# Feed-forward rounds: the first sum's aggregate, norm and deviation each moved ahead of a neighbour

**Profiler page.** How to read it: one execution, slowest core, us unless ns; L and a number is a source line. 1 busy time by engine, 2 the same in 40 slices (tenths; PEclk the granted TensorE clock), 3 DMA queues, 4 the chain that set the end, 5 groups by cost and what they waited for, 6 DMA issues and landing times. The chain is left out here.

```text
span 683.4 us, 12763 instructions; the slowest of 8 cores (678.8 to 683.4 us)
## 1 busy us (share of the span) xinstructions
PE 595.5 (87%) x4079; PEld 466.4 (68%) x4079; DVE 526.7 (77%) x1490; ACT 379.0 (55%) x733; POOL 463.1 (68%) x563
## 2 busy tenths in 40 slices
PE   5999999999998799999999999779899877827577
PEld 5765556565664587788887788678889877405567
DVE  3777877777764788888888888958988854589964
ACT  4575576676753465665656655547777742123331
POOL 3357666767543889999999999843887532357770
PEclk9899999999999999999999999989999999555556
DMA  7300000000002101110430111000000000000000
GB/s 216 87 2 1 2 0 2 2 0 1 2 0 66 33 31 32 35 60 33 85 118 33 62 33 32 1 1 1 1 1 1 1 2 1 0 1 1 5 5 9
DMA packets 12577, 17.12 MB, mean 25 GB/s; under 512 B 2096, under 2 KB 9184, under 8 KB 12384
## 3 DMA queue, kind: packets, MB, share of 16 engines
q1 hardware_dynamic: 12512, 16.32, 8.2%
HBM read 15.92 MB, written 0.33 MB: 24 GB/s over the span
## 5 line engine op out<-in xcount | busy, mean ns | idle before, releaser
L1027 POOL TENSOR_TENSOR qry_weigh<-qry_qf,qry_ksb 128x512 f32<-128x512 f32 x64 | 97.8, 1528 | 6.3 <-DMA qry_ksb<-ks_rows 6.1
L1076 ACT ACTIVATE qry_qf<-qry_qf 128x512 f32<-128x512 f32 x64 | 40.2, 628 | 94.0 <-DVE qry_qf L961 94.0
L523 POOL TENSOR_TENSOR key_half<-key_sq 128x256 f32<-128x256 f32 x64 | 46.8, 731 | 59.5 <-ACT key_sq L761 59.5
L1186 PEld LDWEIGHTS mid_O<-w_G,qry_qnT 128*128 128x128 f32 x512 | 62.8, 194 | 4.8 <-ACT qry_qnT L1100 1.9
L1186 PE MATMUL mid_O<-w_G,qry_qnT 128*128 128x128 f32 x512 | 63.5, 278 | 1.5 <-ACT qry_qnT L1100 1.5
L1031 POOL TENSOR_TENSOR qry_wsum<-qry_weigh 128x256 f32<-128x256 f32 x64 | 59.7, 933 | 6.5 <-DVE qry_den L968 1.5
L657 PE MATMUL mid_E<-key_arg,w_h 128*128 128x512 f32 x128 | 60.0, 592 | 0.0
L369 DVE TENSOR_REDUCE key_rmax<-mid_D 128x1 f32<-128x512 f32 x64 | 43.8, 685 | 16.5 <-PE mid_D L91 16.4
L1019 POOL TENSOR_TENSOR qry_shift<-qry_sq 128x256 f32<-128x256 f32 x64 | 46.9, 732 | 12.7 <-ACT qry_sq L1070 12.5
L973 DVE SCALAR_TENSOR_TENSOR qry_qn<-qry_qf,qry_den 128x1024 f32<-128x1024 f32 x32 | 52.5, 1642 | 1.1
L386 DVE TENSOR_TENSOR key_arg<-mid_D,key_diag 128x512 f32<-128x512 f32 x64 | 44.2, 691 | 2.2
(11 more groups left out here) (311 smaller groups left out, 1765.1 us busy)
## 6 DMA issues: line engine op xcount, KB each, us to landing
qry_ksb<-ks_rows SPq DMA_DIRECT2D x16, 512.0 KB, 3.8
w_wq<-in_L_ffn_w_q SPq DMA_DIRECT2D x1, 1024.0 KB, 11.8
w_x<-in_L_attn_x SPq DMA_DIRECT2D x1, 768.0 KB, 11.8
w_G<-in_L_attn_Wk SPq DMA_DIRECT2D x1, 512.0 KB, 3.7
w_G<-in_L_attn_Wq SPq DMA_DIRECT2D x1, 512.0 KB, 7.4
w_G<-in_L_attn_Wv SPq DMA_DIRECT2D x1, 512.0 KB, 9.8
w_G<-in_L_attn_Wo SPq DMA_DIRECT2D x1, 512.0 KB, 12.9
w_down<-in_L_ffn_down_embed SPq DMA_DIRECT2D x1, 512.0 KB, 10.2
```

The lines of the kernel that those rows point to most:

```text
L523: nc.gpsimd.tensor_tensor(half[:, u, :, :], heads[:, :, 0:DH // 2], heads[:, :, DH // 2:DH], ADD).then_inc(sq_halved, 1)
L1027: nc.gpsimd.tensor_tensor(weigh[:, cols], qf[:, n % 3, cols], ksb[:, b % 2, cols], MUL).then_inc(weighed, 1)
L1186: last = nc.tensor.matmul(pO[:, 0, 0:D], qnT[:, p, :], kv[:, b, p, :], start=(p == 0), stop=(p == PAIRS - 1))
```

**Old kernel.**

| what | value |
|---|---|
| time, median of 3 runs | 684.39 us (684.24 to 685.47) |
| profiled execution, its time / its span | 685.48 us / 683.4 us |
| busy share of the span: PE, VectorE, ScalarE, GpSimd | 87%, 77%, 55%, 68% |
| starts of the minimum (L1324) in six rounds | 491.34, 497.19, 503.05, 508.90, 514.75, 520.61 us |
| in the window 440 to 600 us: GpSimd's split of out1 waited for ScalarE | 28.8 us, 15 times |
| in that window: VectorE's normalised rows waited for GpSimd's deviation | 8.2 us, 16 times |

**Reference program.**

```python
out1 = _layernorm(x + attn_out, ln1_g, ln1_b)
h = jax.nn.elu(out1 @ W1 + b1)
ffn_out = h @ W2 + b2
return _layernorm(out1 + ffn_out, ln2_g, ln2_b)        # "first sum", stage index 1
...
x = x + ga * _L0_attn_ref(h, ...)
h = _layernorm(x, axis=-1) * (1 + cb) + sb             # "last norm", stage index 2
...
q = jnp.einsum('bnd,de->bne', x, w_q)                  # needs mean and covariance over all batches
```

**Modification.** In VectorE's round, the first sum is normalised ahead of the last norm, and its statistics are aggregated directly behind their gathering, ahead of the minimum. In GpSimd's round the first sum's deviation is made ahead of the last norm's. No operation is added or removed.

```diff
@@ VectorE, body
             normalise_x1(it + AHEAD)
+            normalise(1, it - GATED)
             normalise(2, it - TURN2)
-            normalise(1, it - GATED)
             b = it - SUM2
@@ VectorE, body
             gather(1, b)
+            aggregate(1, b)
             b = it - FIRST
             if inside(b, BATCH):
                 dve.wait_ge(z_ready, (b + 1) * FC)
                 wait_free(dve, hid_ready, b)
                 nc.vector.tensor_scalar(ez[:, b % 2, :, :], z[:, b % 2, :, :], 0.0, None, MIN).then_inc(min_ready, 1)
-            aggregate(1, it - SECOND)
@@ GpSimd, body
+            rsigma(1, it - SECOND)
             rsigma(2, it - SUM2)
-            rsigma(1, it - SECOND)
```

**After the run.** Slower: a run takes 1.0% more time than it did.

The changed kernel takes 691.88 us (median, 690.43 to 692.36) against 684.38 us: the ratio is 1.0102, 95% interval [1.0089, 1.0115], so about 7.0 us slower (0.0102 x 684.38); the two medians lie 7.5 us apart, which the interval includes. Forecast were 685.8 us and a range up to 687.4.

A forecast was written before the change was run, and what follows sets the result against it. VectorE, paced through GpSimd's deviations, was taken to bound the feed-forward rounds; 5.86 + 0.38 - 0.10 - 0.14 = 6.00 us a round, over ten rounds 1.4 us more, gave 685.8 us, range 683.3 to 687.4.

The forecast's parts named there:

- What bounds the rounds: Feed-forward rounds, about 480 to 547 us: VectorE, not TensorE, sets the pace, through GpSimd; a round is 5.86 us.
- Sum 5.86 + 0.38 - 0.10 - 0.14 = 6.00 us a round: Feed-forward round: old length plus aggregate, less shorter rows and freed minimum; over ten such rounds 1.4 us more.
- The same four small operations behind the minimum, so those 2.11 us stay: From the minimum's end to the norm that waits: GpSimd's chain for both deviations is unchanged, still 2.11 us.
- The 0.38 us of the aggregate: Ahead of the minimum: the aggregate leaves its hidden place and enters the loop, so the minimum comes 0.38 us later.
- the 0.1 of the shorter rows: At the norm that waits: the last norm's rows are shorter than the first sum's (0.60 against 0.73), giving back about 0.1.
- the 0.14 of the minimum clear of the split: At VectorE's minimum: no longer beside GpSimd's split of out1, it gives back perhaps 0.14 us a round.
- GpSimd's first addition slips in ahead of the minimum: Strongest way to the other side: deviations up to 0.6 us earlier, kernel near 682.0 us; faster by over 0.2%: 0.16.
- that other way: GpSimd's first addition ahead of the minimum: the 0.60 us wait goes and the round falls to about 5.6 us.
- The drain: The stretch behind the last minimum: should hardly move, like the rounds beside the queries.

**Why the prediction was wrong.**

**The main cause.** In the new order GpSimd ends its pair of deviations (one over the root of the variance, one for each norm) with the last norm's, and its next instruction is a piece of an index table (an iota of 1.05 us). VectorE waits for that same deviation to write the last norm's rows, so both start together (503.01 and 503.08 us), and the rows, read from SBUF and written to it, take 1.13 us instead of 0.60. VectorE then comes to hid, the last step of the elu, behind GpSimd's split of out1, and hid takes 1.64 us instead of 1.19. These 0.53 and 0.45 us are, within 0.02, the difference between a round of 6.71 us and one of 5.75, in seven rounds. With each iota held back until the rows were written the changed kernel took 683.96 us, 0.9998 of the kernel before. With the iotas behind all rounds it took 684.25 us, 0.9995 of it. Hid's delay vanished in both without being touched, so in this kernel it followed from the first.

The Trainium skill, "SBUF — State Buffer", section "SBUF: two separate sides", says that VectorE and GpSimd share a pair of SBUF ports as an exclusive lock, taken by a VectorE operation in a two-port mode, or with two SBUF inputs "only against a GpSimd op that reads SBUF", and by GpSimd operations. By that rule the traces agree in all three pairs, if the rows are such a two-port operation, which no row here names: the rows were held by the iota (1.13 against 0.60), hid with its two inputs was held by the split (1.64 against 1.19) and not by the iota, which reads nothing (1.19 us while an iota ran from 500.27 to 501.32).

**What bounds the rounds: right.** The prediction said that VectorE sets the pace through GpSimd's two deviations behind the minimum, and that TensorE would give nothing for an earlier norm of the first sum. In the changed kernel VectorE waited for no product of TensorE between 480 and 560 us, and the rounds of 5.75 us with the iotas taken out are explained by just these terms. In the seven long rounds the other 0.96 us are VectorE's own operations, grown longer.

**The step that failed: "Sum 5.86 + 0.38 - 0.10 - 0.14 = 6.00 us a round".** It took the last norm's rows at their 0.60 us and hid at its 1.19 as if their lengths were their own. The iota was not in the sum at all. In the old order it begins at 494.20 beside the first sum's rows, which are read from PSUM and take 0.73 us with or without it; moving the iotas behind the rounds in the old order gave 684.76 us, a ratio of 0.9995. The swap of the two norms put an operation that can be held in the place of one that cannot. The prediction had itself read that the minimum seems to hold off GpSimd's small addition (0.65 us; the same round's other addition takes 0.22), and didn't ask the same question of every pair that the new order brings together.

**"The same four small operations behind the minimum, so those 2.11 us stay": too long by 0.22 us.** It measured 1.89: the second addition began 0.02 us ahead of the end of the first power instead of 0.08 behind it, and the second power took 0.71 instead of 0.82. So without the overlap the new order would not have been slower: 5.86 + 0.38 - 0.12 - 0.15 - 0.22 = 5.75 us. The 0.38 us of the aggregate were right (hid to minimum 1.52, then 1.90), and so were the 0.1 of the shorter rows (0.64, then 0.52) and the 0.14 of the minimum clear of the split (0.81, then 0.66).

**"GpSimd's first addition slips in ahead of the minimum": not in this kernel.** With both parts of the change it needs the aggregate that ends as the minimum starts: it began at 500.70 us, in the minimum, and ended at 501.26, 0.07 behind it. With the aggregate moved alone, where the addition waits for nothing, it did slip in (0.21 us), and that kernel took 683.76 us, 0.9976 [0.9962, 0.9990] of the kernel before; its round fell to 5.73 us, not to the 5.6 of that other way.

**The same loss, another way.** With the norms and deviations exchanged and the aggregate left behind the minimum the kernel took 691.6 us, 1.0093 of the kernel before, which looks like the same loss. But there a round with no iota took 6.34 us too, on five of eight cores, with the rows at their 0.60: the way from the minimum's end to the rows was 2.29 us instead of 1.89, as the first addition waits for the aggregate behind the minimum, and the split, 0.04 us ahead of hid, made it 1.76. These 0.40 and 0.57, less the 0.38 of the aggregate, lead from 5.75 to 6.34. An equal loss in time is no sign of an equal cause. Why hid comes behind the split in that kernel was not tested.

**The drain "should hardly move": right**, 26.3 against 26.0 us. The seven rounds (6.25 us) and the drain (0.3) make about 6.5 of 7.0 us; the rest is within the interval, which spans 6.1 to 7.9 us.

**What to carry to other kernels.**

When operations of two engines that wait for each other change places, list which pairs now start together, down to work off the path such as tables made in idle time, and ask of each pair whether one can hold the other; a wait that ends on one engine starts both it and the next instruction of the engine that ended it. Such a loss shows as a longer operation and not as a wait: compare the mean length of the same group before and after. Filler work goes behind a wait for the operation that it would hold, if there is idle time behind it (here 0.71 us later, at no cost). Half of a change that costs as much as the whole need not hold its cause: look at the rounds.

**What the runs showed of the hardware.**

- An iota on GpSimd, which reads nothing, lengthened a VectorE operation from SBUF to SBUF from 0.60 to 1.13 us, and left alone one that reads PSUM (0.73), the statistics (0.48) and one with two SBUF inputs (1.19). In the kernel with only the norms and deviations exchanged, a half-sized iota (0.59 us, from 526.22 to 526.81) lengthened it to 0.67 us (526.29 to 526.96): both times it ended 0.15 us behind the iota.
- GpSimd's split and VectorE's hid, each with two inputs in SBUF, hold each other, and who comes first decides: the split took 0.72 us and hid 1.64 with the split first, 1.41 and 1.19 with hid first. Very close starts don't tell: in that same kernel a split recorded 0.03 us ahead of hid (540.26 and 540.29) took 1.81, and hid 1.19.
- GpSimd's power over two columns took 1.13 us beside the minimum (502.99, while the minimum ran to 503.50) and 0.71 to 0.82 elsewhere.
